# Two-field matrix layers of a recommender tower: seven block products in place of eight

## What was changed

In NOT1, NOT2 and AND1 the two fields and the halves of the weight matrix's rows and columns make a 2 by 2 block product. The new kernel computes it as seven products of blocks by Strassen's scheme (Winograd's form), numbered i = 0 to 6, each of 2 (NOT) or 4 (AND) steps "t" of 24 matmuls. The sums of weight blocks are made by accumulating DMAs from GpSimd (a running "chain" for products 1 to 3, one sum for product 4). VectorE makes the sums of activation blocks (`make_t`) and combines products (`part`); ScalarE copies partial products out of PSUM (`snap`) and applies the activation functions (`finish`). Weights and activations are both split step by step, in rings of three buffers. OR1 and MIX go over the rows of the weights in their outer loop, with all eight PSUM banks open. The gathers, transposes and the sum of the remaining fields move to other places; the first two fields are gathered whole before the first product starts. Some inputs are laid out differently in HBM. The core of the diff:

```diff
-        x_hi = sb("x_hi", [P, 4, KT, B], F32R)
-        x_lo = sb("x_lo", [P, 4, KT, B], F32R)
-        w_raw = sb("w_raw", [P, N_RAW, KG, P], F32)
-        w_hi = sb("w_hi", [P, N_SPLIT, KG, P], F32R)
-        w_lo = sb("w_lo", [P, N_SPLIT, KG, P], F32R)
+        fld = sb("fld", [P, 6, KT, B], F32)
+        acc = sb("acc", [P, 2, KT, B], F32)
+        x_hi = sb("x_hi", [P, RING, 2, B], F32R)
+        x_lo = sb("x_lo", [P, RING, 2, B], F32R)
+        w_hi = sb("w_hi", [P, RING, 2 * B], F32R)
+        w_lo = sb("w_lo", [P, RING, 2 * B], F32R)
+        w_ring = sb("w_ring", [P, RING, 2 * B], F32)
+        w_sum = sb("w_sum", [P, 4, 2 * B], F32)
...
-        mm = ctx.enter_context(nc.psum_tensor("mm", [P, 2, 2, B], F32))
-        tp = ctx.enter_context(nc.psum_tensor("tp", [P, 2, KT, P], F32))
+        mm = ctx.enter_context(nc.psum_tensor("mm", [P, 2, 4, B], F32))
...
+        def weight_block(n, mh, kh, p):
+            k = (kh * KP[n] + p) * 2
+            return STAGE_W[n][k * P:(k + 2) * P, mh * B:(mh + 1) * B].rearrange("(k r) m -> r k m", r=P)
...
+        def x_source(n, i, p, reg):
+            if n == NOT1 and i == 0:
+                return banks(odd(n), 2 * p, 2), -1.0
+            if i == 0:
+                return b_of(n, 0, 0, p, reg), -1.0
+            if i == 3:
+                return b_of(n, 1, 1, p, reg), -1.0
+            if i == 5:
+                return b_of(n, 1, 0, p, reg), 1.0
+            return (t_three(n, p) if i == 4 else t_chain(n, p)), 1.0
...
+            def add_to_chain(n, i, p):
+                c = chain(n, p)
+                if i == 1:
+                    pool.wait_ge(chain_in[c], 16 * (chain_round(n, p) + 1))
                 else:
+                    pool.wait_ge(w_ready, pair(n, i - 1, p) + 1)
+                mh, kh = {1: (1, 1), 2: (0, 0), 3: (0, 1)}[i]
+                pool.dma_start(as_pair(w_sum[:, c, :]), weight_block(n, mh, kh, p),
+                               accum_op=ALU.add).then_inc(chain_added[c], 16)
+            def add_to_plain(n, p):
+                t = pair(n, 4, p)
+                q = plain[t] % RING
+                pool.wait_ge(plain_in[q], plain_count(t))
+                pool.dma_start(as_pair(w_ring[:, q, :]), weight_block(n, 1, 0, p),
+                               accum_op=ALU.add).then_inc(summed_in[q], 16)
...
-            def products(bank, wh, wl, x, k, first, last):
-                for j, buf in enumerate(x):
-                    pe.matmul(bank[:, j, :], wh, x_hi[:, buf, k, :], start=first, stop=False)
-                    pe.matmul(bank[:, j, :], wh, x_lo[:, buf, k, :], start=False, stop=False)
-                for j, buf in enumerate(x):
-                    ins = pe.matmul(bank[:, j, :], wl, x_hi[:, buf, k, :], start=False, stop=last)
-                return ins
...
+            def k_tile(n, i, p, half):
+                t = pair(n, i, p)
+                if half == 0:
+                    pe.wait_ge(w_ready, t + 1)
+                    pe.wait_ge(x_ready, t + 1)
+                to = odd(n) if i % 2 else even(n)
+                for m in range(KH):
+                    ins = three(mm[:, to, m, :], t % RING, cols_of(half, m), x_hi[:, t % RING, half, :],
+                                x_lo[:, t % RING, half, :], i in (0, 1, 5) and p == 0 and half == 0,
+                                p == KP[n] - 1 and half == 1)
+                if half == 1:
+                    ins.then_inc(used, 1)
...
+            def three(bank, slot, cols, xh, xl, first, last):
+                wh, wl = w_hi[:, slot, cols], w_lo[:, slot, cols]
+                pe.matmul(bank, wh, xh, start=first, stop=False, skip_group_check=True)
+                pe.matmul(bank, wh, xl, start=False, stop=False, skip_group_check=True)
+                return pe.matmul(bank, wl, xh, start=False, stop=last, skip_group_check=True)
...
+            banks_free(NOT1, 0)
+            k_tile(NOT1, 0, 0, 0)
+            k_tile(NOT1, 0, 0, 1)
+            pe.wait_ge(x_ready, 2)
+            pe.wait_ge(raw_act, 2)
+            for bt in range(BT):
+                pe.wait_ge(rows_in[BT + bt], 16)
+                transpose_rows(1, bt, 0, odd(NOT1))
+            k_tile(NOT1, 0, 1, 0)
+            pe.wait_ge(raw_act, 3)
+            pe.wait_ge(raw_dve, 2)
+            for bt in range(BT):
+                transpose_rows(1, bt, 1, odd(NOT1))
+            k_tile(NOT1, 0, 1, 1)
+            for n in (NOT1, NOT2, AND):
+                for i in range(1 if n == NOT1 else 0, N_PROD):
+                    banks_free(n, i)
+                    for p in range(KP[n]):
+                        for half in range(2):
+                            k_tile(n, i, p, half)
+            for k in range(2 * KT):
+                t, x = W_OR + k, X_OR + k // 2
+                pe.wait_ge(w_ready, t + 1)
+                if k % 2 == 0:
+                    pe.wait_ge(x_ready, x + 1)
+                for j, m in enumerate(ORDER):
+                    if k == 0:
+                        pe.wait_ge(parted, 18) if m >= KH else pe.wait_ge(finished, 44 + m + 1)
+                    ins = three(mm[:, m // KH, m % KH, :], t % RING, cols_of(m // KH, m % KH),
+                                x_hi[:, x % RING, k % 2, :], x_lo[:, x % RING, k % 2, :], k == 0, k == 2 * KT - 1)
+                    if k == 2 * KT - 1:
+                        ins.then_inc(or_done, 1)
+                if k < 2 * KT - 1:
+                    ins.then_inc(used, 1)
...
+            def split_x(t):
+                n, i, p = product_of(t)
+                if t >= RING:
+                    act.wait_ge(used, x_used(t - RING))
+                x_there(n, i, p)
+                src, sign = x_source(n, i, p, reg)
+                act.activation(flat(x_hi[:, t % RING, :, :]), src, ACT.Copy, scale=sign).then_inc(x_hi_ready, 1)
...
+            def snap(n, i):
+                act.wait_ge(used, pair(n, i, KP[n] - 1) + 1)
+                mh, field = {0: (0, 0), 1: (1, 1), 2: (0, 1)}[i]
+                act.activation(out_tiles(n, mh, field, 0, KH), banks(odd(n) if i == 1 else even(n), 0, KH),
+                               ACT.Copy).then_inc(snapped, 1)
+            def finish(n, i):
+                mh, field = {3: (0, 1), 4: (1, 1), 5: (0, 0), 6: (1, 0)}[i]
+                func = ACT.Tanh if n == NOT2 else ACT.Relu
+                act.wait_ge(used, pair(n, i, KP[n] - 1) + 1)
+                for m in range(KH):
+                    if i < 6:
+                        act.wait_ge(parted, 6 * n + 2 * (i - 3) + m // 2 + 1)
+                    to = out_tiles(n, mh, field, m, 1)
+                    c = (C_N1, C_N2, C_A1)[n] + mh * KH + m
+                    act.activation(to, to if i < 6 else mm[:, even(n), m, :], func, bias=bias[:, c:c + 1],
+                                   scale=-1.0 if i == 3 else 1.0).then_inc(finished, 1)
...
+            for t in range(3, W_OR):
+                if t == 26:
+                    reg.update(load_regions(act))
+                over, late = ends(t - RING), ends(t - RING - 1)
+                split_w(t)
+                if over and over[1] in (5, 6):
+                    finish(*over)
+                split_x(t)
+                if over and over[1] in (0, 1, 2):
+                    snap(*over)
+                if late and late[1] in (3, 4):
+                    finish(*late)
...
+            def make_t(t):
+                n, i, p = product_of(t)
+                if t not in made:
+                    return
...
+                if i == 1:
+                    dve.wait_ge(x_ready, pair(n, 0, p) + 1)
+                    ins = dve.tensor_tensor(t_chain(n, p), b_of(n, 0, 1, p, reg), b_of(n, 0, 0, p, reg), ALU.subtract)
+                elif i == 2:
+                    dve.wait_ge(x_ready, pair(n, 1, p) + 1)
+                    ins = dve.tensor_tensor(t_chain(n, p), b_of(n, 1, 1, p, reg), t_chain(n, p), ALU.subtract)
+                elif i == 4:
+                    dve.wait_ge(t_made, made[pair(n, 1, p)])
+                    ins = dve.tensor_tensor(t_three(n, p), b_of(n, 0, 1, p, reg), b_of(n, 1, 1, p, reg), ALU.subtract)
+                else:
+                    dve.wait_ge(x_ready, pair(n, 2, p) + 1)
+                    ins = dve.tensor_tensor(t_chain(n, p), b_of(n, 1, 0, p, reg), t_chain(n, p), ALU.subtract)
+                ins.then_inc(t_made, 1)
+            def part(n, i):
+                dve.wait_ge(used, pair(n, i, KP[n] - 1) + 1)
+                dve.wait_ge(snapped, 3 * n + {3: 3, 4: 2, 5: 1}[i])
+                mh, field = {3: (0, 1), 4: (1, 1), 5: (0, 0)}[i]
+                for h in range(2):
+                    to = out_tiles(n, mh, field, 2 * h, 2)
+                    dve.tensor_tensor(to, banks(even(n) if i == 4 else odd(n), 2 * h, 2), to,
+                                      ALU.subtract if i == 5 else ALU.add).then_inc(parted, 1)
...
+            for t in range(3, W_OR):
+                if t == 26:
+                    reg.update(load_regions(dve))
+                over = ends(t - RING)
```

(270 more changed lines are left out.)

1023 lines of the change are left out of this document (430 added, 593 removed).

## The computation

```python
iv = [tbl_f[ids[:, f]] for f in range(8)]                      # eight times 512 x 1024
t = tanh(relu(x_not @ Wn1 + bn1) @ Wn2 + bn2)                  # NOT: two fields, 1024 -> 1024 -> 1024
iv[not_idx] = t
def pair_fuse(pairs, W1, b1, W2, b2):                          # W1 is 2048 x 1024
    v = concat(iv[pairs[:, 0]], iv[pairs[:, 1]])
    return relu(v @ W1 + b1) @ W2 + b2
z = (pair_fuse(and_pairs).sum(1) + pair_fuse(or_pairs).sum(1)  # two AND pairs, one OR pair
     + fields_in_no_pair.sum(1)) / count
h = relu(concat(z, dense_ctx) @ W_top1 + b_top1)               # 1040 -> 512
y = relu(h @ W_top2 + b_top2) @ W_top3                         # 512 -> 256 -> 1
```

## Where the time went without the edit

| quantity | kernel before |
|---|---|
| median of 3 runs | 590.28 us (589.46 to 591.0) |
| span of the profiled execution | 589.2 us |
| TensorE busy | 576.3 us (98%), 2599 instructions |
| VectorE busy | 287.4 us (49%) |
| ScalarE busy | 184.6 us (31%) |
| GpSimd busy | 157.3 us (27%) |
| TensorE idle, largest waits | 4.5 us for VectorE's low weight part, 4.1 us for gathered rows, 1.6 us for the identity |
| chain of work that ended last | TensorE 78%, GpSimd 5%, VectorE 5%, DMA 5%, ScalarE 2% |
| DMA | 74.53 MB, mean 126 GB/s |

### One profiled run, no edit

The page is one execution under the profiler, slowest core; times in us unless marked ns, Lnnn a source line. Parts: engine busy times, 40 slices in busy tenths (PEclk is TensorE's granted clock), DMA queues, the critical chain, the costliest instruction groups (busy, mean ns, idle before and its releaser), DMA issues.

```text
span 589.2 us, 7460 instructions
## 1 busy us (share of the span) xinstructions
PE 576.3 (98%) x2599; PEld 477.2 (81%) x2599; DVE 287.4 (49%) x358; ACT 184.6 (31%) x296; POOL 157.3 (27%) x158
## 2 busy tenths in 40 slices
PE   6999999999899999999999999999999999999998
PEld 6987887887688887888888888888888888888885
DVE  2577576576645575132133036655576643333332
ACT  2432422423342262122022115333433432232343
POOL 4446345307867656020221122310000000000000
PEclk9799999999899999999999999999999999999999
DMA  8937867824565434121221222493333223233320
GB/s 182 361 87 253 270 212 234 264 71 125 168 212 164 142 92 135 53 74 52 89 84 49 81 89 72 103 197 98 97 91 105 89 89 108 90 98 98 92 87 0
DMA packets 87598, 74.53 MB, mean 126 GB/s; under 512 B 7551, under 2 KB 78263, under 8 KB 87576
## 3 DMA queue, kind: packets, MB, share of 16 engines
q1 hardware_dynamic: 73394, 36.20, 21.4%
q0 software_dynamic: 11712, 37.95, 20.3%
q10 hardware_dynamic: 2470, 0.10, 0.3%
HBM read 72.14 MB, written 2.10 MB: 126 GB/s over the span
## 4 chain that ended last, share of the span: by engine, by line
PE 78%; POOL 5%; DVE 5%; DMA 5%; issue 4%; ACT 2%; DVEq 1%; ACTq 0%
PE mm L347 25%; PE mm L348 25%; PE mm L350 25%; POOL nat L282 5%; DVE nat L718 2%; DMA nat<-table,quarter_rows 1%; DMA tanh_out<-table,field_rows_i 1%; DMA nat<-table,rows_i 1%; PE tp L341 1%; PE mm L408 1%; DMA tanh_out<-first_row 1%; DVE and_hidden L850 1%; DVE x_lo L750 1%; ACT tanh_out L562 1%; DVE w_lo L709 1%
## 5 line engine op out<-in xcount | busy, mean ns | idle before, releaser
L347 PE MATMUL mm<-x_hi,w_hi 128*128 128x512 f32 x792 | 309.7, 391 | 4.7 <-DVE w_lo L709 4.5
L348 PE MATMUL mm<-x_lo,w_hi 128*128 128x512 f32 x792 | 308.9, 390 | 0.0
L350 PE MATMUL mm<-x_hi,w_lo 128*128 128x512 f32 x792 | 268.4, 390 | 0.0
L709 DVE TENSOR_TENSOR w_lo<-w_raw,w_hi 128x512 fp32r<-128x512 f32 x138 | 95.3, 691 | 207.4 <-ACT w_hi L509 207.0
L509 ACT ACTIVATE w_hi<-w_raw 128x512 fp32r<-128x512 f32 x138 | 86.9, 631 | 329.0 <-PE mm L350 313.5
L347 PEld LDWEIGHTS mm<-x_hi,w_hi 128*128 128x128 f32 x792 | 148.9, 188 | 38.5 <-DVE w_lo L709 6.7
L350 PEld LDWEIGHTS mm<-x_hi,w_lo 128*128 128x128 f32 x792 | 149.2, 188 | 31.3
L348 PEld LDWEIGHTS mm<-x_lo,w_hi 128*128 128x128 f32 x792 | 149.0, 188 | 30.8
L282 POOL DMA_INDIRECT nat<-table,quarter_rows x96 | 100.8, 1050 | 167.4 <-DVE nat L718 84.8
L282 POOL DMA_INDIRECT tanh_out<-table,field_rows_i x32 | 37.5, 1170 | 36.2 <-DVE and_hidden L850 28.6
L718 DVE STREAM_TRANSPOSE nat<-nat 128x1024 f32<-128x1024 f32 x16 | 34.1, 2142 | 7.5 <-DMA nat<-table,quarter_rows 7.5
(11 more groups left out here) (100 smaller groups left out, 230.7 us busy)
## 6 DMA issues: line engine op xcount, KB each, us to landing
w_raw<-Wa SPq DMA_DIRECT2D x48, 256.0 KB, 2.6
w_raw<-Wo SPq DMA_DIRECT2D x48, 256.0 KB, 2.6
w_raw<-Wn SPq DMA_DIRECT2D x32, 256.0 KB, 4.7
w_raw<-Wt SPq DMA_DIRECT2D x10, 256.0 KB, 2.7
rem_dram<-and_hidden POOLq DMA_DIRECT2D x4, 512.0 KB, 3.6
nat<-rem_dram POOLq DMA_DIRECT2D x4, 512.0 KB, 8.5
nat<-table,quarter_rows POOLq DMA_INDIRECT x96, 2.8
tanh_out<-table,field_rows_i POOLq DMA_INDIRECT x32, 6.0
```

Of the source, the lines that this page charges most:

```text
L347: pe.matmul(bank[:, j, :], wh, x_hi[:, buf, k, :], start=first, stop=False)
L348: pe.matmul(bank[:, j, :], wh, x_lo[:, buf, k, :], start=False, stop=False)
L350: ins = pe.matmul(bank[:, j, :], wl, x_hi[:, buf, k, :], start=False, stop=last)
L709: dve.tensor_tensor(w_lo[:, c % N_SPLIT, :, :], w_raw[:, c % N_RAW, :, :], w_hi[:, c % N_SPLIT, :, :].bitcast(F32), ALU.subtract).then_inc ...
```

## Expected

TensorE was taken to bound the kernel where the change acts, never idle in steady stretches. 590.3 - 43.4 (matmuls) + 5 (waits) + 3 (start) - 3 (hole) = 552 us, 8 times in 10 between 544 and 570.

## Timing with the edit

Run time went down by 7.2%.

The new kernel takes 547.92 us (median of four runs, 546.1 to 549.17) beside 590.46 us for the kernel before on the same chip. The ratio is 0.928, with a 95% interval of 0.925 to 0.931. The profiled execution took 546.1 us, with a span of 544.3 us beside 589.2 us before.

What follows compares the result with a forecast made beforehand.

Steps and rivals of the forecast that it cites:

- 192 fewer matmuls: NOT layers and first AND layer: seven products in place of eight save 192 matmuls at 0.226 us each, 43.4 us.
- Short waits of 5 us: NOT2: VectorE's 62 us against TensorE's 76 us fits, but three products in a row near 100% add some 5 us.
- The start costs 3 us: Before the first product: waiting for four row gathers, transposes and split moves it from 21.25 to about 26 us, net +3 us.
- The 3 us hole between 120 and 160 us: TensorE's idle time in that stretch of the kernel before should go, -3 us.
- The strongest way to end slower: Weight sums: nine chained products each waiting 5.5 us return 50 us, time near 602 us; slower overall given 0.05.

## Afterwards

### Why the prediction was right

The forecast was 552 us, between 544 and 570; 547.9 us was measured. **The main cause is the one it named: 192 fewer matmuls on an engine that never waits in these stages** (NOT1, NOT2 and AND1, now computed with seven products of blocks in place of eight). It priced them at 0.226 us each, 43.4 us. With as many matmuls put back into the new kernel, and nothing else changed, the time rose from 547.9 to 591.3 us, by 43.4 us, to 1.002 of the kernel before (interval 1.000 to 1.004). The price of a matmul was read from a stretch in which TensorE was idle for no moment at full clock, and that is why it held.

The traces show the same stage by stage, from the first start of a stage to that of the next. NOT1 took 82.4 us in place of 93.6, NOT2 76.2 in place of 92.3, AND1 152.3 in place of 175.1. With 48, 48 and 96 matmuls fewer, at 0.226 us, that should be 10.8, 10.8 and 21.7 us less; what goes beyond that, 5.3 us in NOT2 above all, goes with holes of the kernel before that are gone. OR1, the stage behind the products, took 6.1 us longer (93.1 in place of 87.0), and all that follows took as long as before (120.4 and 120.3 us).

The smaller terms of the sum, +5, +3 and -3 us, were less good. They measured some +6, -1 and -5 us, so that they came to nothing in place of 5 us; that is most of the 4 us between forecast and result. In what follows a step is 24 matmuls of one product, 5.4 us; a hop is one addition to a running sum of weight blocks:

- *Short waits of 5 us, because VectorE comes near its limit in three products in a row.* The size was about right, the place and the cause were wrong. In the product stages TensorE did not wait at all once the first product had begun, though VectorE was busy for 34.2 of 40 us (in NOT2, forecast at 62 of 76 us, for 58.6); what was made ahead was enough. 4.8 us of idle time (6.1 us by the matmuls that did not start) turned up in OR1, where VectorE's queue stood 7.6 us behind gathers, and these behind a 19.5 us wait of GpSimd for a buffer. With four of these gathers issued ahead of that wait the holes went and the kernel took 540.1 us, with VectorE's work unchanged.
- *The start costs 3 us, with the first product at about 26 us.* Mis-sized. It began at 19.99 us, 0.9 us earlier than before (20.90 us; the forecast's 21.25 is a later row of the chain). Its first twelve matmuls ran at half rate, which cost about 2.5 us, yet NOT1 as a whole lost nothing against its number of matmuls. I added the wait for four gathers to the old landing time of 15.8 us, and passed over that the setup ahead of the gathers changes too: the first gather is issued at 4.5 us in place of 7.9 us, and each group of 128 gathered rows is transposed while the next one lands.
- *The 3 us hole between 120 and 160 us goes.* It did: 155 matmuls start in that stretch before, 178 after, and the clock there is 1.00 in place of 0.96. So it had cost more than its idle time: 23 x 0.225 = 5.2 us.
- *The strongest way to end slower: the chain of weight sums, at 5.5 us for each of nine chained products, 602 us.* It did not happen: ScalarE waited for weight sums four times, 10.2 us in all, between 31 and 54 us, and TensorE had no idle time there or later in the product stages. But the margin is small: with each sum of products 2 and 3 issued one step later the kernel took 568.2 us. The idle time that this made in the product stages, 13.6 us, lies in the two NOT stages alone, where a hop has two steps; in AND1, with four, it is zero. With each of these sums made by two transfers, the first of which GpSimd waits for, the kernel took 607.3 us, slower than the one before: there AND1, too, stood still for 26.5 us, behind gathers in GpSimd's queue.

The forecast had no price for the accumulating transfer. The new kernel's trace has one: the additions to the running sums, 512 KB each, landed 5.8 us after their issue for the NOT weights and 5.9 us for those of AND1 (medians of twelve). A plain transfer of that size took 3.8 us when issued by SyncE (median, AND1's weights) and 3.3 us when issued by GpSimd (median of four, to HBM).

The Trainium skill, "DMA: Bandwidth & Descriptors", section "Anatomy of one DMA — SWDGE (gpsimd) path", gives a fit of 2.0 us plus the bytes at 436 GB/s for a transfer issued by GpSimd, an estimate of 3.2 us here. The trace agrees for the plain one to HBM. It does not for an accumulating one, whose 5.8 us include some 1.3 us in which GpSimd issues it; the measured time decides. Why it takes longer, no run here shows.

### What to carry to other kernels

Where one engine never waits, the gain from taking work off it is the number of instructions taken off times their distance in a stretch without idle time, as long as what the others get in exchange fits between. Check that stage by stage and by queue: here VectorE at 85% for 40 us did no harm. Look for new holes also where an in-order queue was reordered, and not only where work was added: four gathers behind a wait for a buffer cost some 7 us, and all the added sums cost TensorE no idle time. A hidden chain should be told with its margin: here one step of delay (5.4 us) turned nothing into some 20 us.

### What the runs showed of the hardware

A hole on TensorE is longer than its idle time. In the new kernel, run a second time unchanged, the idle time in OR1 was 5.2 us, but from 320 to 400 us it started 326 matmuls where a full stretch has 355: 29 x 0.225 = 6.5 us, and with the four gathers issued earlier, which took the holes away, the span was 6.7 us shorter. The reason is in the rows: a matmul shows 0.39 us though the next one starts 0.225 us later, so the shown ends reach into each hole, and the first matmul after one shows 0.50 us. The Trainium skill, "Perfetto Trace Analysis", section "Summary: the profiler window per engine type", says that TensorE's end times are estimates; the trace agrees, and counting starts avoids them. Of the 7.5 us between the medians of these two, about 1 us stays unexplained; it is within what the runs scatter.

The first twelve product matmuls of the new kernel ran at half rate, 0.43 us apart from 20.0 to 25.2 us, and those behind them 0.23 us apart. TensorE had only 32 short transposes to do between 8.9 and 16.9 us, with gaps for the gathers, and 3.1 us of idle time before the first product; the granted clock of 20 to 40 us is 0.87.
